# The second expert layer's index list: half of it added while the other half is still routed, 112 tile rows on GpSimd

## The chip, the cores and the metric

One core of a Trainium2 chip. Its engines run their own instruction streams and meet through semaphores: TensorE (PE), VectorE (DVE), ScalarE (ACT), GpSimd (POOL), and SyncE (SP), which issues most of the transfers. The metric is the device time of one launch in microseconds (us).

## The reference

The program is a small network of two blocks over 16 images of 128 channels and 32 x 32 pixels. A block normalises, runs a convolution-like mixer, and then a mixture of experts over the 16384 tokens. The part that matters here is the second mixture of experts, with 8 experts, the best 2 for each token, and room for C = 2560 tokens in each expert:

```
probs = softmax(xf @ gate_w.T);  topk_vals, topk_idx = top_k(probs, 2)
flat_e = topk_idx.reshape(N * K)
pos = cumsum(onehot(flat_e))[own row, flat_e] - 1      # place of an item in its expert's queue
keep = pos < C
buf = zeros(E, C + 1, D).at[flat_e, where(keep, pos, C)].set(xf[token_ids])
h = gelu(buf[:, :C] @ w1 + b1);  expert_out = h @ w2 + b2
out = sum over the two of expert_out[flat_e, pos] * weight * keep
```

## The kernel before

Tokens lie in SBUF as 128 blocks of 128 (`NBLK` = 128, 128 partitions by 128 blocks). Routing gives each of a token's two choices a slot, `expert * 2560 + place`, cut into a tile number (`row_tile`, slot // 128, 0 to 159) and a lane (`row_lane`, slot % 128). The experts then need the list the other way round: for each of the 160 tiles and 128 lanes, which token stands there. GpSimd gathers the tokens by that list (L707), TensorE, ScalarE and VectorE run the experts in groups of four tiles, and GpSimd scatters the results (L721).

The list is made without any scatter, by one-hot products. There are 256 items, `HOTS`, one for each block and choice, the first half's blocks first. For item `n`:

- ScalarE makes a 128 x 128 matrix `lanes[n % 8]` of signs, each column against the item's lane (L1327);
- VectorE makes a 128 x 160 tile row `tiles[n % 8]`: the token's number where the column is the item's tile, else 0 (L1866), a TENSOR_SCALAR with the operations `is_equal` and `mult` and two scalars for each partition;
- TensorE adds their product into the PSUM region `inverse` (L1086), 128 x 160, and counts it on `hot_done`. A float32 product appears as two records in the profile.

Both rings have 8 places (`ONE_HOT_RING`): item n waits for `hot_done` of item n - 8. When all 256 are added, VectorE copies the sum out (L1870), TensorE takes differences between neighbouring lanes in one product (L1090), and VectorE turns the result into `result_at` and `token_at` (L1872 to L1876), for which GpSimd's first gather waits (`norm4_ready`).

Ahead of it stands the routing, in two halves of 64 blocks. On VectorE the order is `router(0)`, `router(1)`, `route(GROUPS)`, `router(2)`, `router(3)`, `route(GROUPS + 1)`, and then the tile rows. `router` makes the norms' statistics (64 BATCH_NORM_STATS2, L1834, for a half) and finishes the logits; `route` picks the best two (L1575 to L1598), waits for the rank products, and works out the slots (L1607 to L1668). Its last instruction (L1668) counts on `slots_ready`: to 4 with the first half, to 5 with the second. On TensorE stand the router's transposes and logit products for eight turns, the first half's rank products (`ranks(GROUPS)`, L878 and L879) between them after six, then `ranks(GROUPS + 1)`, then the 256 products. On ScalarE stand the router's copies, `weights(GROUPS)`, more copies, `weights(GROUPS + 1)` (two Sigmoids, L1223 and L1224) and then the 256 lanes. GpSimd makes its constants after the first layer (L682 to L695) and then waits for the finished list.

The rank products write `gp[0]` and `gp[1]`; `inverse` lies in `gp[1]`, and `next_place` in `zp[0]`. `tp[0]` holds the router's transposed tokens until ScalarE has copied them (L1299).

The four waits that set the order are these:

```
pe.wait_ge(sem("ranks_read"), GROUPS + 2)          # TensorE, ahead of all 256 products
act.wait_ge(sem("slots_ready"), GROUPS + 2)        # ScalarE, ahead of all 256 lanes
route(GROUPS + 1)                                  # VectorE, ahead of all 256 tile rows
pool.wait_ge(sem("norm4_ready"), NBLK // TURN4 + 2)  # GpSimd, ahead of the gathers
```

Of the kernel before, what the change touches and what calls it, by code (L numbers as in the profile page):

```python
# [9 lines left out]
ALU = mybir.AluOpType  # L10
ACT = mybir.ActivationFunctionType
# [93 lines left out]
E8 = 8  # L105
# [4 lines left out]
GB = NBLK // 2  # L110
# [7 lines left out]
GROUPS = len(G_VISITS)  # L118
# [11 lines left out]
CT = CAP // P  # L130
# [2 lines left out]
TURN4 = 4 * KB  # L133
QT = 4
ONE_HOT_RING = 8
GATHERS_AHEAD = 4
FIN_RING = 4
FIN_SEMS = (("y_in0", CHUNKS + TAIL // 2), ("y_in1", TAIL // 2), ("yf_in0", 0), ("yf_in1", 0))
# [31 lines left out]
def metaformer(nc, x, se_w1, se_b1, se_w2, se_b2, down_w, gus, moe_wg, moe_w1, moe_w2, moe_w3, moe_b3,  # L170
               codebook, conv_bias, gate_w, ffn_w1, ffn_b1, ffn_w2, ffn_b2, out):
    hid = se_w1.shape[0]
    with ExitStack() as ctx:
        sems = {}

        def sem(name):
            if name not in sems:
                sems[name] = ctx.enter_context(nc.semaphore(name))
            return sems[name]
# [3 lines left out]
        tp = [ctx.enter_context(nc.psum_tensor(f"tp{i}", [P, 1024], F32)) for i in range(2)]  # L183
        zp = [ctx.enter_context(nc.psum_tensor(f"zp{i}", [P, 512], F32)) for i in range(2)]
        gp = [ctx.enter_context(nc.psum_tensor(f"gp{i}", [P, 512], F32)) for i in range(2)]
# [89 lines left out]
        lane_no = arena.take(P)  # L275
        cap_tile = arena.take(E8 * CT)
        row_value = arena.take(2, NBLK)
        row_lane, row_tile = arena.take(2, NBLK), arena.take(2, NBLK)
# [24 lines left out]
        assert arena.at <= front_end  # L303
        lanes = [arena.take(P) for _ in range(ONE_HOT_RING)]
        tiles = [arena.take(E8 * CT) for _ in range(ONE_HOT_RING)]
        quad_t = [arena.take(QT * P) for _ in range(2)]
# [33 lines left out]
        def rank_ps(r):  # L340
            return (tp[1][:, 0:512], tp[1][:, 512:1024]) if r == 2 else gp
# [11 lines left out]
        CHUNK_AT = {P_FIRST[g] + START[g] + CADENCE[g] * n: G_FIRST[g - 1] // KC + n  # L353
                    for g in (1, 2) for n in range(G_BLOCKS[g - 1] // KC)}

        inverse, next_place = gp[1][:, 0:E8 * CT], zp[0][:, 0:E8 * CT]
        UNUSED = 2 * TOKENS + 1
        HOTS = [(blk, k) for blk in range(NBLK) for k in range(2)]

# [205 lines left out]
        def _(pool):  # L565
            g = nc.gpsimd
            n = [0]
# [125 lines left out]
                            pattern=[[-1, P]], channel_multiplier=1).then_inc(sem("hot_const"), 1)  # L693
            pool.wait_ge(sem("x2_ready"), CHUNKS + TAIL)
            g.memset(quad_all, 0.0).then_inc(sem("hot_const"), 1)  # L695
            pool.wait_ge(sem("hot_const"), 3)

            per = CT // QT

            def gather(Q):  # L700

                m = Q % per
                if Q >= per:
                    pool.wait_ge(sem("quad_n_ready"), Q - per + 1)
                for q in range(QT):
                    tile = QT * Q + q
                    g.indirect_dma_start(quad_in[m][:, q, :], None, table,  # L707
                                         bass.IndirectOffsetOnAxis(ap=token_at[:, tile:tile + 1].bitcast(U32), axis=0)
                                         ).then_inc(sem(f"quad_in{m}"), 16)

            pool.wait_ge(sem("table_out"), 16 * (NBLK // TURN4 + 1))
            pool.wait_ge(sem("norm4_ready"), NBLK // TURN4 + 2)
            for Q in range(GATHERS_AHEAD):
                gather(Q)
            for Q in range(E8 * per):
                if Q + GATHERS_AHEAD < E8 * per:
                    gather(Q + GATHERS_AHEAD)
                pool.wait_ge(sem("yq_ready"), Q + 1)
# [6 lines left out]
        def _(pe):  # L725
            t = nc.tensor
# [141 lines left out]
            def ranks(r):  # L868

                pe.wait_ge(sem("picked"), r + 1)  # L870
                if r < 2:
                    pe.wait_ge(sem("g2_ready"), (40, 64)[r])
                    pe.wait_ge(sem("lg_ready"), (3, 6)[r])
                else:
                    pe.wait_ge(sem("ranks_read"), r)
                mask_r = e_tmp[:, 2].rearrange("p k e -> p (k e)")
                wide = E8 * (G_BLOCKS + (GB, GB))[r]
                t.matmul(rank_ps(r)[0][:, 0:wide], upper, mask_r[:, 0:wide], start=True, stop=True)  # L878
                t.matmul(rank_ps(r)[1][:, 0:wide], ones, mask_r[:, 0:wide], start=True, stop=True).then_inc(sem("ranked"), 1)  # L879
# [128 lines left out]
            def chunk_up(n, u):  # L1008

                if n >= 2:  # L1010
                    pe.wait_ge(sem("tnc4_ready"), n - 1)
                for k in range(KB):
                    m = t.transpose(tp[u][:, P * k:P * k + P], xt[:, KB * n + k, :], ident)
                m.then_inc(sem("x3_t_done"), 1)

            def chunk_logits(n, u):

                pe.wait_ge(sem("tnc4_ready"), n + 1)
                if n >= 2:
                    pe.wait_ge(sem("lg4_raw"), n - 1)  # L1020
                for k in range(KB):
                    m = t.matmul(zp[u][:, E8 * k:E8 * k + P], tnc4[u][:, k, :],
                                 gate_s.rearrange("p (a e) -> p a e", a=1).to_broadcast([P, P // E8, E8]), start=True, stop=True)
                m.then_inc(sem("lg4_done"), 1)

            def router(turn, last=False):
                chunk_up(2 * turn + 1, 1)
                chunk_logits(2 * turn, 0)
                if not last:
                    chunk_up(2 * turn + 2, 0)  # L1030
                chunk_logits(2 * turn + 1, 1)
# [4 lines left out]
            ranks(GROUPS)  # L1036
            for turn in range(EARLY, NBLK // KB // 2):
                router(turn, turn == NBLK // KB // 2 - 1)
            ranks(GROUPS + 1)


            per = CT // QT
# [37 lines left out]
                    quad_down(Q, u, s)  # L1080

            pe.wait_ge(sem("ranks_read"), GROUPS + 2)
            for n, (blk, k) in enumerate(HOTS):
                pe.wait_ge(sem("lane_ready"), n + 1)
                pe.wait_ge(sem("tile_ready"), n + 1)
                t.matmul(inverse, lanes[n % ONE_HOT_RING], tiles[n % ONE_HOT_RING], start=(n == 0), stop=(n == len(HOTS) - 1)  # L1086
                         ).then_inc(sem("hot_done"), 1)
            pe.wait_ge(sem("hot_const"), 2)
            pe.wait_ge(sem("norm4_ready"), NBLK // TURN4 + 1)
            t.matmul(next_place, next_less, here, start=True, stop=True).then_inc(sem("hot_done"), 1)  # L1090
# [21 lines left out]
        def _(act):  # L1112
            A = nc.scalar.activation
# [104 lines left out]
            def weights(r):  # L1218

                act.wait_ge(sem("gap"), r + 1)  # L1220
                first, blocks = (G_FIRST + (0, GB))[r], (G_BLOCKS + (GB, GB))[r]
                part = slice(first, first + blocks)
                A(weight[:, 0, part], top[:, 2, 0:blocks], ACT.Sigmoid)  # L1223
                A(weight[:, 1, part], top[:, 2, 0:blocks], ACT.Sigmoid, scale=-1.0).then_inc(sem("weighed"), 1)  # L1224
# [64 lines left out]
            for n in range(TAIL):  # L1289
                blk = G_FIRST[2] + KB * n  # L1290
# [16 lines left out]
            def router(turn, last=False):  # L1307
                chunk_out(2 * turn + 1, 1)
                logits_out(2 * turn, 0)
                if not last:  # L1310
                    chunk_out(2 * turn + 2, 0)
                logits_out(2 * turn + 1, 1)
# [3 lines left out]
            weights(GROUPS)  # L1316
            for turn in range(EARLY, NBLK // KB // 2):
                router(turn, turn == NBLK // KB // 2 - 1)
            weights(GROUPS + 1)


            act.wait_ge(sem("hot_const"), 1)
            act.wait_ge(sem("slots_ready"), GROUPS + 2)
            for n, (blk, k) in enumerate(HOTS):
                if n >= ONE_HOT_RING:
                    act.wait_ge(sem("hot_done"), n - ONE_HOT_RING + 1)
                A(lanes[n % ONE_HOT_RING], lane_no, ACT.Sign, bias=row_lane[:, k, blk:blk + 1], scale=-1.0  # L1327
                  ).then_inc(sem("lane_ready"), 1)

            per = CT // QT  # L1330

# [36 lines left out]
        def _(dve):  # L1368
# [423 lines left out]
            for turn in range(TAIL // 2):  # L1792
                o = Order(dve, sem("dve_sum"), turn, 4 + STAT_LINKS + RSQRT_LINKS, CHUNKS * SUM_LINKS)
                first = G_FIRST[2] + 2 * KB * turn
# [65 lines left out]


            dve.wait_ge(sem("hot_const"), 1)
            for n, (blk, k) in enumerate(HOTS):
                if n >= ONE_HOT_RING:
                    dve.wait_ge(sem("hot_done"), n - ONE_HOT_RING + 1)
                v.tensor_scalar(tiles[n % ONE_HOT_RING], cap_tile, row_tile[:, k, blk:blk + 1], row_value[:, k, blk:blk + 1],  # L1866
                                ALU.is_equal, ALU.mult).then_inc(sem("tile_ready"), 1)
# [93 lines left out]
```

## Time and profile before

| | |
|---|---|
| median of 3 runs | 2065.4 us (2060.53 to 2071.53) |
| profiled execution | 2059.78 us, span 2058.1 us |
| TensorE busy | 1702.7 us (83%) |
| VectorE busy | 1188.4 us (58%) |
| ScalarE busy | 783.5 us (38%) |
| GpSimd busy | 895.8 us (44%) |

The span is the time from the first to the last instruction in the profile; the execution's own time is 1.7 us longer. All times of rows are counted from the start of the span. A table of stretches has, after the length, the busy time of PE, PEld (TensorE's weight loads), DVE, ACT and POOL with the number of instructions in brackets, TensorE's granted clock as a share of 2.4 GHz, the mean share of the DMA engines, and GB/s. In a timeline, the bracket at the end of a row is the idle time before it and what ended it. In a table of groups, the busy time, the mean time of one in ns, and the idle time before them stand behind the bars.

### The profile page before, as it was taken

The numbers are of one execution on the slowest core, as the hardware profiler recorded it, in microseconds if no ns is written. First come the engines' busy times: TensorE is split into PE (matmuls) and PEld (weight loads), VectorE is DVE, ScalarE is ACT, GpSimd is POOL, SyncE is SP. The second block draws the span as 40 slices with busy tenths as digits, with TensorE's granted clock in tenths as the row PEclk, the third lists the DMA queues.
The fourth block names the chain that finished last, engine by engine and source line by source line (L and its number), as shares of the span: only waits on it lengthen the run. The fifth ranks groups of instructions, "written<-read, shape, count | busy, mean of one in ns | idle before, by whom it ended". The sixth has DMA issues, their size and how long they took to land.

```text
span 2058.1 us, 35965 instructions
## 1 busy us (share of the span) xinstructions
PE 1702.7 (83%) x10285; PEld 1472.0 (72%) x10285; DVE 1188.4 (58%) x4520; ACT 783.5 (38%) x1711; POOL 895.8 (44%) x939
## 2 busy tenths in 40 slices
PE   6898899899689998999999983886397888887833
PEld 5788788788578997999998873886395555555522
DVE  4377678677347544677768866569893211111167
ACT  4323333233235443455555542013394333333312
POOL 3000001444467777777754451000005777777710
PEclk8999999999899999999999996998698999999955
DMA  4267555765568885666666645652101222222177
GB/s 144 63 116 105 115 108 105 141 121 103 138 147 200 213 204 153 199 203 208 212 182 186 191 123 141 133 131 87 59 2 40 66 64 65 65 64 65 52 248 252
DMA packets 263908, 268.39 MB, mean 130 GB/s; under 512 B 69460, under 2 KB 232079, under 8 KB 262588
## 3 DMA queue, kind: packets, MB, share of 16 engines
q1 hardware_dynamic: 201532, 198.41, 39.4%
q0 software_dynamic: 28416, 55.89, 9.3%
q10 hardware_dynamic: 33792, 12.06, 2.2%
q8 instruction: 80, 1.31, 0.3%
q14 instruction: 88, 0.72, 0.1%
HBM read 167.37 MB, written 89.67 MB: 125 GB/s over the span
## 4 chain that ended last, share of the span: by engine, by line
PE 38%; POOL 20%; DVE 15%; issue 13%; DMA 10%; ACT 2%; DVEq 1%; SPq 1%; POOLq 0%; ACTq 0%
POOL arena L707 7%; POOL results L721 7%; PE tp L907 6%; DMA slots<-arena 5%; PE zp L765 5%; POOL slots L636 4%; PE tp L917 4%; PE gp L1086 4%; PE gp L929 3%; PE zp L929 3%; DMA out<-arena 3%; PE zp L917 2%; PE tp L845 2%; DVE arena L1714 1%; PE gp L896 1%
## 5 line engine op out<-in xcount | busy, mean ns | idle before, releaser
L636 POOL DMA_INDIRECT slots<-arena x256 | 254.1, 993 | 487.7 <-issue 402.9
L675 POOL DMA_INDIRECT results<-arena x304 | 303.8, 999 | 163.0 <-DVE arena L1699 82.7
L707 POOL DMA_INDIRECT arena<-table,arena x160 | 153.3, 958 | 348.2 <-DVE arena L1876 299.8
L765 PE MATMUL zp<-arena 128*128 128x256 f32 x1024 | 236.8, 385 | 10.3 <-ACT arena L1141 10.0
L907 PE MATMUL tp<-arena 128*128 128x256 f32 x912 | 222.1, 380 | 0.8 <-DMA arena<-in_L_ffn_b 0.8
L765 PEld LDWEIGHTS zp<-arena 128*128 128x128 f32 x1024 | 194.1, 193 | 37.4 <-ACT arena L1141 11.7
L1714 DVE SCALAR_TENSOR_TENSOR arena<-tp,arena 128x256 f32<-128x256 f32 x304 | 134.8, 480 | 120.9 <-PE tp L917 94.5
L1228 ACT ACTIVATE arena<-tp 128x512 f32<-128x512 f32 x152 | 90.9, 598 | 263.9 <-PE tp L907 261.7
L1341 ACT ACTIVATE arena<-tp,arena 128x512 f32<-128x512 f32 x160 | 109.9, 687 | 184.4 <-PE tp L1070 184.4
L721 POOL DMA_INDIRECT results<-arena x160 | 156.7, 979 | 49.8 <-issue 48.4
L1901 DVE TENSOR_TENSOR arena<-zp,arena 128x512 f32<-128x512 f32 x40 | 27.6, 691 | 258.9 <-PE zp L1057 258.9
L907 PEld LDWEIGHTS tp<-arena 128*128 128x128 f32 x912 | 162.0, 191 | 16.7 <-DMA arena<-in_L_ffn_b 1.1
L1057 PEld LDWEIGHTS zp<-arena 128*128 128x128 f32 x1280 | 153.2, 196 | 24.1 <-issue 24.1
L1070 PE MATMUL tp<-arena 128*128 128x512 f32 x320 | 168.5, 654 | 0.8 <-ACT arena L1334 0.8
L917 PE MATMUL tp<-arena 128*128 128x256 f32 x608 | 158.8, 384 | 5.8 <-DVE arena L1714 4.9
L1057 PE MATMUL zp<-arena 128*128 128x128 f32 x1280 | 152.1, 278 | 0.0
L1243 ACT ACTIVATE arena<-arena 128x128 f32<-128x128 f32 x304 | 134.0, 499 | 32.9 <-DMA arena<-slots 32.8
L929 PEld LDWEIGHTS gp<-arena 128*128 128x128 f32 x912 | 114.5, 194 | 7.2 <-issue 3.4
L929 PEld LDWEIGHTS zp<-arena 128*128 128x128 f32 x912 | 113.2, 192 | 6.6 <-issue 3.1
L929 PE MATMUL gp<-arena 128*128 x912 | 115.8, 277 | 0.6
L917 PEld LDWEIGHTS tp<-arena 128*128 128x128 f32 x608 | 104.3, 192 | 16.3 <-DVE arena L1714 6.9
L929 PE MATMUL zp<-arena 128*128 x912 | 114.8, 276 | 0.6
(289 smaller groups left out, 3166.8 us busy)
## 6 DMA issues: line engine op xcount, KB each, us to landing
arena<-in_L_ffn_W SPq DMA_DIRECT2D x304, 192.0 KB
arena<-results SPq DMA_DIRECT2D x56, 512.0 KB, 5.1
arena<-slots SPq DMA_DIRECT2D x152, 134.0 KB
arena<-taps SPq DMA_DIRECT2D x64, 224.0 KB, 4.6
table<-arena SPq DMA_DIRECT2D x4, 2144.0 KB
arena<-in_x SPq DMA_DIRECT2D x8, 1024.0 KB, 11.8
arena<-arena SPq DMA_DIRECT2D x128, 64.0 KB
arena<-in_x SPq DMA_DIRECT2D x16, 512.0 KB, 14.5
```

The costliest lines, as they stand in the source:

```text
L636: g.indirect_dma_start(slots[r], bass.IndirectOffsetOnAxis(ap=slot[:, k, blk:blk + 1].bitcast(U32), axis=0), rows[:, blk, :], None, bounds ...
L675: g.indirect_dma_start(results, bass.IndirectOffsetOnAxis(ap=row_at[:, q:q + 1].bitcast(U32), axis=0), y_tiles[:, q, :], None, bounds_chec ...
L707: g.indirect_dma_start(quad_in[m][:, q, :], None, table, bass.IndirectOffsetOnAxis(ap=token_at[:, tile:tile + 1].bitcast(U32), axis=0)).th ...
L721: g.indirect_dma_start(results, bass.IndirectOffsetOnAxis(ap=result_at[:, tile:tile + 1].bitcast(U32), axis=0), y_quad[Q % 2][:, q, :], No ...
L765: t.matmul(dst, wg[:, j, k, :], xs[c][:, :, k, 0:P], start=(k == 0), stop=False)
L907: m = t.matmul(h_ps[c], w13[:, p, 0, P * c:P * c + P], tok_t[u], start=True, stop=True)
L917: t.matmul(g_ps[c], w13[:, p, 1, P * c:P * c + P], tok_t[u], start=True, stop=True).then_inc(sem("g_done" if c < FC0 - 1 else "g_end"), 1)
L929: m = t.matmul(y_ps[u][:, P * q:P * q + P], act_h[u][:, c, P * q:P * q + P], m2_s[:, bass.ds(e, 1), c, :], start=(c == 0), stop=(c == FC0 ...
L1057: m = t.matmul(zp[u][:, P * q:P * q + P], hid_t[u][:, c, P * q:P * q + P], fw2[s][:, c, :], start=(c == 0), stop=(c == FC1 - 1))
L1070: t.matmul(tp[c // 2][:, 512 * (c % 2):512 * (c % 2) + 512], fw1[s][:, P * c:P * c + P], quad_t[u], start=True, stop=True).then_inc(sem("h ...
L1243: last = A(tok_n[T % 2][:, q, :], src[:, 0:P], ACT.Identity, bias=src[:, SHIFT:SHIFT + 1], scale=src[:, RSTD:RSTD + 1])
L1714: v.scalar_tensor_tensor(out=act_h[u][:, c, :], in0=g_ps[c], scalar=b3_s[:, bass.ds(e, 1), c:c + 1].rearrange("p a c -> p (a c)"), in1=act ...
```

## The change

- GpSimd makes the tile rows of items 0 to 111 (`POOL_HOTS`), from the moment at which the first half is routed (`slots_ready` 4); VectorE makes those of items 112 to 255, after the second half's routing as before.
- ScalarE makes lanes 0 to 63 (`HOTS_BEFORE_RANKS`) ahead of the second half's weights, lanes 64 to 127 behind them, and waits for the second half's slots only then.
- TensorE adds items 0 to 63 ahead of the second half's rank products and the others behind them. For an item below 112 it waits for GpSimd's count (`hot_const`), else for VectorE's (`tile_ready`).
- `inverse` lies in `tp[0]` instead of `gp[1]`.

The diff, in the order of the file: constants, places, GpSimd, TensorE, ScalarE, VectorE.

```
+HOT_CONSTS, POOL_HOTS, HOTS_BEFORE_RANKS = 3, 112, 64
...
-        inverse, next_place = gp[1][:, 0:E8 * CT], zp[0][:, 0:E8 * CT]
+        inverse, next_place = tp[0][:, 0:E8 * CT], zp[0][:, 0:E8 * CT]
...
-            pool.wait_ge(sem("hot_const"), 3)
+            pool.wait_ge(sem("hot_const"), HOT_CONSTS)
+
+            pool.wait_ge(sem("slots_ready"), GROUPS + 1)
+            for n, (blk, k) in enumerate(HOTS[0:POOL_HOTS]):
+                if n >= ONE_HOT_RING:
+                    pool.wait_ge(sem("hot_done"), n - ONE_HOT_RING + 1)
+                g.tensor_scalar(tiles[n % ONE_HOT_RING], cap_tile, row_tile[:, k, blk:blk + 1], row_value[:, k, blk:blk + 1],
+                                ALU.is_equal, ALU.mult).then_inc(sem("hot_const"), 1)
...
+            def add_hots(first, count):
+                for n in range(first, first + count):
+                    pe.wait_ge(sem("lane_ready"), n + 1)
+                    if n < POOL_HOTS:
+                        pe.wait_ge(sem("hot_const"), HOT_CONSTS + n + 1)
+                    else:
+                        pe.wait_ge(sem("tile_ready"), n - POOL_HOTS + 1)
+                    t.matmul(inverse, lanes[n % ONE_HOT_RING], tiles[n % ONE_HOT_RING], start=(n == 0),
+                             stop=(n == len(HOTS) - 1)).then_inc(sem("hot_done"), 1)
+
+            add_hots(0, HOTS_BEFORE_RANKS)
             ranks(GROUPS + 1)
+            add_hots(HOTS_BEFORE_RANKS, len(HOTS) - HOTS_BEFORE_RANKS)
...
             pe.wait_ge(sem("ranks_read"), GROUPS + 2)
-            for n, (blk, k) in enumerate(HOTS):
-                pe.wait_ge(sem("lane_ready"), n + 1)
-                pe.wait_ge(sem("tile_ready"), n + 1)
-                t.matmul(inverse, lanes[n % ONE_HOT_RING], tiles[n % ONE_HOT_RING], start=(n == 0), stop=(n == len(HOTS) - 1)
-                         ).then_inc(sem("hot_done"), 1)
...
+            def add_lanes(first, count):
+                for n in range(first, first + count):
+                    blk, k = HOTS[n]
+                    if n >= ONE_HOT_RING:
+                        act.wait_ge(sem("hot_done"), n - ONE_HOT_RING + 1)
+                    A(lanes[n % ONE_HOT_RING], lane_no, ACT.Sign, bias=row_lane[:, k, blk:blk + 1], scale=-1.0
+                      ).then_inc(sem("lane_ready"), 1)
+
+            act.wait_ge(sem("hot_const"), 1)
+            act.wait_ge(sem("slots_ready"), GROUPS + 1)
+            add_lanes(0, HOTS_BEFORE_RANKS)
             weights(GROUPS + 1)
-            act.wait_ge(sem("hot_const"), 1)
+            add_lanes(HOTS_BEFORE_RANKS, 2 * GB - HOTS_BEFORE_RANKS)
             act.wait_ge(sem("slots_ready"), GROUPS + 2)
-            for n, (blk, k) in enumerate(HOTS):
-                if n >= ONE_HOT_RING:
-                    act.wait_ge(sem("hot_done"), n - ONE_HOT_RING + 1)
-                A(lanes[n % ONE_HOT_RING], lane_no, ACT.Sign, bias=row_lane[:, k, blk:blk + 1], scale=-1.0
-                  ).then_inc(sem("lane_ready"), 1)
+            add_lanes(2 * GB, len(HOTS) - 2 * GB)
...
-            for n, (blk, k) in enumerate(HOTS):
+            for n, (blk, k) in list(enumerate(HOTS))[POOL_HOTS:]:
```

## Rows read from the trace of the kernel before

**Rows 1.** The chain that ended last, 1476 to 1555 us: start us, us, what

```profile
1475.85 0.24 DVE arena L1668
...
1476.67 75.78 PE gp L1086 x512
...
1552.47 0.34 DVE arena L1870
```

**Rows 2.** Stretches: length, busy PE, PEld, DVE, ACT, POOL, granted clock, DMA share, GB/s

```profile
1422.00:1458.00 36.00, 0.09 (x1) 0.00 (x0) 33.93 (x137) 0.61 (x3) 0.00 (x0) 0.56 0.29 122
1458.00:1462.00 4.00, 3.76 (x4) 1.17 (x4) 0.18 (x1) 0.02 (x1) 0.00 (x0) 0.50 0.00 0
...
1476.00:1480.00 4.00, 3.33 (x13) 3.37 (x13) 3.79 (x14) 3.83 (x13) 0.00 (x0) 0.50 0.01 4
...
1490.00:1552.00 62.00, 62.00 (x432) 62.00 (x430) 60.50 (x210) 61.84 (x212) 0.00 (x0) 1.00 0.01 1
```

**Rows 3.** Timeline, both rank products and the second half's routing: start us, us, engine, line

```profile
1410.33 1.12 PE L878 MATMUL gp<-arena 128*128 128x512 f32 x2 [0.31 <-DVE arena L1598]
1410.41 1.28 ACT L1223 ACT_TABLE_LOAD   x1
...
1411.29 1.02 PE L879 MATMUL gp<-arena 128*128 128x512 f32 x2
...
1426.16 0.23 DVE L1668 TENSOR_SCALAR arena<-arena 128x128 f32<-128x128 f32 x1
...
1457.50 0.68 DVE L1598 TENSOR_TENSOR arena<-arena 128x512 f32<-128x512 f32 x1
1457.62 0.26 ACT L1223 ACTIVATE arena<-arena 128x64 f32<-128x64 f32 x1 [35.27 <-DVE arena L1597]
...
1458.24 2.08 PE L878 MATMUL gp<-arena 128*128 128x512 f32 x2 [36.15 <-DVE arena L1598]
...
1460.10 1.92 PE L879 MATMUL gp<-arena 128*128 128x512 f32 x2
...
1462.06 1.53 DVE L1607 TENSOR_TENSOR_SCAN arena<-arena,gp 128x64 f32<-128x64 f32 x8 [3.87 <-PE gp L879]
```

**Rows 4.** Timeline of GpSimd from 1250 to 1560 us: start us, us, engine, line

```profile
1253.45 2.33 POOL L695 MEMSET arena<- 128x2680 f32 x1 [12.87 <-DVE arena L1731]
1555.58 1.02 POOL L707 DMA_INDIRECT arena<-table,arena  x1 [299.80 <-DVE arena L1876]
```

**Rows 5.** Groups of instructions by line, GpSimd, whole span: busy us, mean ns

```profile
L602 POOL TENSOR_SCALAR_AFFINE_SELECT arena<-arena 128x128 f32<-128x128 f32 x1 | 0.3, 292 | 0.1
...
L686 POOL IOTA arena<- 128x160 f32 x1 | 0.3, 262 | 0.0
```

**Rows 6.** Timeline, GpSimd beside VectorE, 1236 to 1254 us: start us, us, engine, line

```profile
1236.71 4.97 DVE L1731 TENSOR_TENSOR arena<-arena 128x1024 f32<-128x1024 f32 x4 [10.32 <-DMA arena<-results]
...
1238.01 1.34 POOL L689 TENSOR_SCALAR_AFFINE_SELECT arena<-arena 128x128 f32<-128x128 f32 x1
1239.49 1.08 POOL L692 TENSOR_SCALAR_AFFINE_SELECT arena<-arena 128x128 f32<-128x128 f32 x1
...
1248.51 4.87 DVE L1731 TENSOR_TENSOR arena<-arena 128x1024 f32<-128x1024 f32 x4
```

**Rows 7.** Groups of instructions by line, VectorE, 1426.4 to 1476.15 us

```profile
L1834 DVE BATCH_NORM_STATS2 arena<-arena 128x6 f32<-128x128 f32 x64 | 12.5, 278 | 0.0
...
L1576 DVE TENSOR_TENSOR arena<-arena 128x512 f32<-128x512 f32 x2 | 1.4, 692 | 0.1
...
L1575 DVE TENSOR_REDUCE arena<-arena 128x64 f32<-128x512 f32 x2 | 1.4, 686 | 0.1
...
L1846 DVE TENSOR_TENSOR arena<-arena 128x256 f32<-128x256 f32 x2 | 0.8, 425 | 0.1
...
L49 DVE SCALAR_TENSOR_TENSOR arena<-arena 128x32 f32<-128x32 f32 x6 | 1.1, 192 | 0.2
```

**Rows 8.** The page: the chain that ended last, by line, whole span

```profile
POOL arena L707 7%; POOL results L721 7%; PE tp L907 6%; DMA slots<-arena 5%; PE zp L765 5%; POOL slots L636 4%; PE tp L917 4%; PE gp L1086 4%; PE gp L929 3%; PE zp L929 3%; DMA out<-arena 3%; PE zp L917 2%; PE tp L845 2%; DVE arena L1714 1
```


## The prediction

> **What bounds the kernel now.** I read the chain that ended last around the change first [rows 1]. VectorE's last instruction of the second half's routing (L1668) ends at 1476.1 us, TensorE's 512 matmul records of L1086 (256 products of two each) follow without a break until 1552.45, and then come short VectorE steps around one matmul, and GpSimd's gathers from 1555.58 [rows 4]. Nothing else is in the chain there, so the 76 us of one-hot products lie on the path whole. Behind them the chain lies mainly on GpSimd's gathers and scatters, 7% of the span each [rows 8]: the work that follows starts when the list is ready and runs at its own pace. Every microsecond by which 1552.45 moves earlier should thus move the end by a microsecond.
>
> The stretches come next [rows 2]. At the full clock (granted 1.00, the level of 2.4 GHz) TensorE does 432 records in 62.0 us, 0.287 us per product, and ScalarE's 212 lanes in the same 62.0 us are 0.2925 apiece; I take 0.29 us per item. At granted 0.50 (1.2 GHz), where the products begin after a pause of 14.65 us, 13 records take 3.33 us: 0.51 us per item. The 256 items cost 75.78 us against 256 x 0.287 = 73.5, so the slow beginning costs 2.3 us. Ahead of them TensorE is idle: 0.09 us busy in 1422 to 1458, then four rank products.
>
> The timeline shows the room [rows 3]: the first half is routed at 1426.4, the second half's picks at 1458.2, its rank products take 1458.24 to 1462.0 at the low clock, and VectorE goes on at 1462.06 until 1476.1. The same four products of the first half, behind a busy TensorE, took 2.0 us (1410.33 to 1412.3). GpSimd does nothing from 1255.8 to 1555.58 [rows 4].
>
> **The change, part by part.** *Start.* Items 0 to 127 belong to the first half. ScalarE's lanes, GpSimd's tile rows and TensorE's products of items 0 to 63 can start at 1426.4, as nothing else is queued on the three then; the wait for the first half is behind them at once. Moving the sums to the bank pair `tp[0]` costs nothing: the router's last read of it is over by 1422 [rows 2]. Sign lanes ahead of Sigmoid: the one table load there stands ahead of the first half's Sigmoids (1410.41), none ahead of the second half's at 1457.62, and copies lay between the two [rows 3], so I charge 0; if Sign and Sigmoid did drive each other out, a load of 1.28 us would lie between lane 63 and the weights, which VectorE needs only after its ranks.
>
> *The price of a tile row on GpSimd (p)* is what the trace doesn't show: there is no two-operation TENSOR_SCALAR with two scalars per partition on it. Nearest rows [rows 5]: an iota that writes 128x160 takes 0.262 us, and an affine select that reads, compares, selects and writes 128x128 takes 0.292 where VectorE leaves it alone; at the same time per column, 160 columns are 0.365. Lower bound 0.26 (a pass that only writes), upper bound 0.73 (the comparison and the product each a pass of 0.365). I take 0.45: one instruction with one input and one output, so nearer to one pass, with something for the second operation and the two scalars.
>
> *What VectorE does to it.* Beside VectorE's additions of 128x1024 with both inputs in SBUF, the same affine select took 1.34 and 1.08 us instead of 0.29, and ended each time just after an addition did [rows 6]. So a GpSimd instruction that reads waits for such an addition to end. The additions themselves: four took 4.97 us with GpSimd beside them and 4.87 without, 0.05 us for each of the two meetings. Between 1426.4 and 1476.1 [rows 7], VectorE has 13 such instructions of 128x512 at 0.69 us (the row of L1576 stands for them), 6 of 128x256 at 0.42 (L1846) and 38 small ones near 0.19 (L49): 57 x 0.05 = 2.8 us of delay if each meets GpSimd, 45 of them (2.2 us) ahead of the rank products and 12 (0.6) behind. GpSimd runs freely beside the 64 statistics (12.5 us) and the reductions of L1575's kind (0.69 each).
>
> The Trainium skill (SBUF — State Buffer, "Who interferes with whom") says that the later of the two is blocked until the earlier's whole instruction is done. Our rows agree for GpSimd, but show VectorE delayed by only 0.05 us; what the rule would cost if it held for VectorE too is the second rival below.
>
> *The walk with p = 0.45.* To the picks, now at 1458.2 + 2.2 = 1460.4: free stretches 12.5 + 4 x 0.69 = 15.2 us, 34 tile rows; one for each of the 14 large additions; 10.8 us of small work, 24 at most. That is 72, so the 64 are done before the picks and the rank products are not held up, though the margin is only 8. They run on a TensorE that has been working: 2.1 us in place of 3.8, done at 1462.5. VectorE's remaining 14.0 + 0.6 us end at 1477.1. GpSimd, 8 tile rows ahead by its ring and held there meanwhile, makes 5 beside the large additions and 10.5/0.45 = 23 in the rest: 100 at 1477.1, the last 12 by 1482.5. Then VectorE's 144 tile rows, at 144 x 0.29 = 41.8 us, end the products at 1524.3. Gain 1552.45 - 1524.3 = 28.1 us, of which the 2.3 of slow beginning and the 1.7 of faster rank products are part, less 2.8 of delay.
>
> *With the bounds.* p = 0.26: GpSimd is never last, the walk ends at 1477.0 + 41.8 = 1518.8, gain 33.7. p = 0.73: only 47 rows by the picks, 17 more at 0.73 put the rank products 12.4 us late (done 1474.9); VectorE ends at 1489.5 with GpSimd at 92, the other 20 take until 1504.1, the products end at 1545.9, gain 6.5. By the same walk the gain is zero at p = 0.80 and -10 us at 0.93.
>
> [...]
>
> *Added waits, and who stands behind them.* TensorE's wait for tile row 64 has the rank products behind it, and VectorE's routing behind those: the price is in the walk with 0.73. ScalarE's 64 lanes stand ahead of the second half's weights, which VectorE needs only after its ranks. GpSimd's gathers stand behind its 112 rows and need the finished list anyway. The table's writes, which the gathers also wait for, leave the DMA engines idle from well before the new end of the list (share 0.01 in 1490 to 1552, and 0.00 already in 1458 to 1462) [rows 2]: nothing is late next.
>
> **The rivals.** *Slower: a tile row on GpSimd costs 0.93 us or more.* Place: the wait of TensorE for GpSimd's rows, ahead of the rank products and of item 112. For it: 1.08 and 1.34 us beside VectorE [rows 6]. Against: those met additions of 1.22 us; here the largest are 0.69 and a third of the time is free. At 1.0 us each, 1426.4 + 112 + 2.1 + 41.8 = 1582.3: 30 us lost, 2090 us. *VectorE held for whole GpSimd instructions:* 57 meetings at half a row (0.23) are 13 us, all of it on the routing; it ends near 1487, the products near 1532 with some rows left over: gain 20, 2040 us. Against it are the 0.05 us. *TensorE stays at 1.2 GHz while GpSimd feeds it:* its items come every 0.45 us, so it pauses; at 0.51 each, 112 items and the rank products at 3.8 us end at 1426.8 + 57.1 + 3.8 = 1487.7, then 2.3 + 41.8: 1531.8, gain 20.6, 2039 us. For it: 0.50 to 0.56 wherever TensorE was idle. Against: at 0.51 it would be busy all the time, and in the products that lifted the clock. *No difference:* p between 0.68 and 0.93, where what GpSimd makes early is paid back in late rank products.
>
> **How the numbers follow.** The profiled execution took 2059.78 us (span 2058.1 and 1.7 around it), 5.6 below the median of 2065.4 and a little under the lowest run, 2060.53. 2059.8 - 28.1 = 2031.7; as the median lies higher, I add half the difference: 2034. Chances: the walk with p up to 0.68: 0.62; VectorE held: 0.11; low clock: 0.09; no difference: 0.10; slower: 0.08. Half a per cent (10 us) is what a measurement here can tell from none; so faster 0.82, same 0.10, slower 0.08. The range starts at the gain of 33.7 with 3 us for the runs' own spread, 2023, and reaches to p = 0.73 (2053.3) with the same 2.8: 2056. It holds the walk and the two middle rivals.
>
> **What would show it.** Right: GpSimd rows from 1426.4 with starts 0.4 to 0.6 us apart, long only beside two-input VectorE work; rank products near 1460 and about 2 us long; VectorE's routing over near 1477; 144 VectorE rows after it, and the products ending near 1524. Wrong: rank products well after VectorE's L1598, VectorE instructions of L1576's kind much longer than 0.69, a clock of 0.5 between 1430 and 1475, or VectorE waiting for product 105 after its routing for more than 10 us.

## The result, and the profile after

The changed kernel took 2084.7 us (median of 10 runs) against 2065.9 us for the kernel before (10 runs): a ratio of 1.0099 on record, 95% interval 1.0077 to 1.012 (the two medians alone give 1.0091). By the medians it is slower by 18.8 us; the forecast was 2034 us, from a walk that gained 28.1. The two profiled executions have spans of 2088.1 and 2058.1 us, 30.0 apart; as the ten executions of the kernel before lie between 2058.17 and 2073.18, one pair of them is no measure of the loss.

The chain of the changed kernel (start us, us, what) has GpSimd's tile rows (L703) where the one-hot products stood alone in [rows 1]; lines after L356 have moved, L1055 is now the product of L1086, L1888 the tile row of L1866, L1690 the last instruction of a half's routing (L1668).

```profile
1425.37 67.93 POOL arena L703 x73
...
1528.75 0.87 PE tp L1055 x2
1529.63 42.26 PE tp L1055 x290
1575.00 1.07 POOL arena L715
```

GpSimd starts at 1425.37, as soon as the first half is routed, as forecast. The chain names 73 of its rows, to 1493.3, and from there mostly products of 0.87 us that lie end to end until 1529.63. But these products only keep GpSimd's pace, as the next view shows. Behind them the products run for 42.26 us without a break, also as forecast (41.8), and the gathers begin 3.1 us after, as in [rows 4]. The new thing is the length of the first part. GpSimd's line by itself, with least, median and largest duration in ns, and below it what its engine waited for (us, times):

```profile
L703 POOL TENSOR_SCALAR arena<-arena x112: 887/894/1398, 1425.4 to 1528.6; 128x160 f32<-128x160 f32 x112
...
  DVE arena L1690: 172.6, 1
```

GpSimd waited once, for the first half's routing ahead of row 0, and never for a product: its 104.1 us of rows fill the time from 1425.37 to 1529.5. So the ring of eight did not hold it, and TensorE was not the pace. A tile row costs GpSimd 0.887 us at least and 0.894 in the median: 112 of them are 104.1 us of busy time, 0.93 on the mean, as some beside VectorE's work are longer. The prediction had 0.45 and an upper bound of 0.73. The stretches (columns as in [rows 2]) show that it is not VectorE that keeps GpSimd:

```profile
1422.00:1458.00 36.00, 28.79 (x66) 16.56 (x66) 34.09 (x131) 15.58 (x41) 32.63 (x35) 0.55 0.29 123
1458.00:1490.00 32.00, 31.09 (x76) 18.09 (x76) 3.86 (x13) 13.99 (x37) 32.00 (x36) 0.54 0.00 1
1500.00:1529.00 29.00, 28.11 (x65) 16.24 (x66) 4.92 (x18) 13.05 (x33) 29.00 (x34) 0.50 0.00 1
1529.00:1572.00 43.00, 42.86 (x292) 42.24 (x292) 39.62 (x140) 41.06 (x139) 0.48 (x1) 0.97 0.00 1
```

In 1458 to 1490 and in 1500 to 1529, where VectorE is mostly idle (3.86 of 32 us, 4.92 of 29), GpSimd makes 36 and 34 rows, 0.89 and 0.85 us apiece (a row cut by the edge of a stretch counts in it), without a pause. TensorE's granted clock is 0.50 to 0.55 in the three stretches in which GpSimd feeds it (0.50 is 1.2 GHz), and 0.97 in the last one. Its busy time looks full there too (31.09 of 32 us), but the ends of its records are modelled; at the same granted 0.50 an item took 0.51 us in [rows 2].

VectorE's own rows, the counterpart of [rows 3], show what was late because of it:

```profile
1424.95 0.23 DVE L1690 TENSOR_SCALAR arena<-arena 128x128 f32<-128x128 f32 x1
...
1459.75 0.68 DVE L1620 TENSOR_TENSOR arena<-arena 128x512 f32<-128x512 f32 x1
1488.47 1.53 DVE L1629 TENSOR_TENSOR_SCAN arena<-arena,gp 128x64 f32<-128x64 f32 x8 [28.03 <-PE gp L887]
...
1502.90 0.26 DVE L1690 TENSOR_SCALAR arena<-arena 128x128 f32<-128x128 f32 x1
1524.48 0.36 DVE L1888 TENSOR_SCALAR arena<-arena 128x160 f32<-128x160 f32 x1 [21.31 <-PE tp L1055]
```

The second half's picks end at 1460.43, near the walk's 1460.4, though the first half was routed 1.2 us earlier in this execution, so they took 1.2 us longer than in the walk. But VectorE then waits 28.03 us for its rank products, which stand behind item 63, and after its routing (1503.2) another 21.31 us for the 105th product (item 104) before it may make its own first row, as the ring lets item 112 begin only then. From the end of the first half's routing to the end of the products it is 1425.2 to 1571.9, 146.7 us, against 1426.4 to 1552.45, 126.1 us, before [rows 1, 3]: 20.6 us more, against 18.8 between the medians.

### The profile page after: what moved, and what is told of

The parts are those of the page before. It is cut to its first block, busy times and chain, and to the rows that moved or that the text cites. A ratio compares the mean times of both kernels' runs of the same rounds, so it can differ in the third digit from the quotient of the medians.

```text
span 2088.1 us, 35967 instructions
## 1 busy us (share of the span) xinstructions
PE 1751.1 (84%) x10285; PEld 1486.0 (71%) x10285; DVE 1159.4 (56%) x4408; ACT 795.1 (38%) x1711; POOL 1001.7 (48%) x1051
## 4 chain that ended last, share of the span: by engine, by line
PE 37%; POOL 22%; issue 13%; DVE 13%; DMA 11%; ACT 2%; DVEq 1%; SPq 1%; POOLq 0%; ACTq 0%
POOL results L729 6%; POOL arena L715 6%; PE tp L915 5%; POOL slots L637 5%; PE zp L773 5%; DMA slots<-arena 4%; PE tp L1055 4%; DMA out<-arena 3%; PE tp L925 3%; POOL arena L703 3%; PE gp L937 3%; PE zp L937 3%; PE zp L925 2%; PE tp L853 1%; DVE arena L1736 1%
## 5 line engine op out<-in xcount | busy, mean ns | idle before, releaser
L715 POOL DMA_INDIRECT arena<-table,arena x160 | 153.2, 958 | 94.0 <-issue 48.4
L703 POOL TENSOR_SCALAR arena<-arena 128x160 f32<-128x160 f32 x112 | 104.1, 943 | 172.6 <-DVE arena L1690 172.6
L915 PEld LDWEIGHTS tp<-arena 128*128 128x128 f32 x912 | 162.0, 191 | 17.9 <-DMA arena<-in_L_ffn_b 2.3
L1091 PE MATMUL tp<-arena 128*128 128x512 f32 x320 | 162.7, 635 | 0.8 <-ACT arena L1356 0.8
L1259 ACT ACTIVATE arena<-arena 128x128 f32<-128x128 f32 x304 | 134.0, 499 | 34.6 <-DMA arena<-slots 34.5
L1055 PE MATMUL tp<-arena 128*128 128x160 f32 x512 | 135.0, 402 | 13.7 <-POOL arena L703 7.9
L1055 PEld LDWEIGHTS tp<-arena 128*128 128x128 f32 x512 | 95.8, 240 | 53.2 <-ACT arena L1341 44.6
```

The costliest lines, as they stand in the source:

```text
L703: g.tensor_scalar(tiles[n % ONE_HOT_RING], cap_tile, row_tile[:, k, blk:blk + 1], row_value[:, k, blk:blk + 1], ALU.is_equal, ALU.mult).th ...
L715: g.indirect_dma_start(quad_in[m][:, q, :], None, table, bass.IndirectOffsetOnAxis(ap=token_at[:, tile:tile + 1].bitcast(U32), axis=0)).th ...
L915: m = t.matmul(h_ps[c], w13[:, p, 0, P * c:P * c + P], tok_t[u], start=True, stop=True)
L1091: t.matmul(tp[c // 2][:, 512 * (c % 2):512 * (c % 2) + 512], fw1[s][:, P * c:P * c + P], quad_t[u], start=True, stop=True).then_inc(sem("h ...
```

## The experiments

After the result the theory was this. **A**: a tile row costs GpSimd 0.89 us by its own form, and nothing else in the forecast was wrong. The rivals: **B**, waiting for VectorE makes the 0.89; **C**, TensorE at 1.2 GHz paces GpSimd through the ring of eight; **D**, the late rank products make the loss.

**What the form costs alone.** Two kernels are the kernel before with instructions of other forms added in GpSimd's idle stretch, into scratch that nothing reads:

```
+            forms = [
+                (4, lambda q: g.tensor_scalar(to(q, wide), at(wide), first, other, ALU.is_equal, ALU.mult)),
+                (4, lambda q: g.tensor_scalar(to(q, wide), at(wide), first, None, ALU.is_equal)),
...
+            for turns, form in forms:
+                for again in range(2):
+                    for q in range(turns):
+                        last = form(q)
+                    last.then_inc(sem("probe_own"), 1)
```

> The kernel before, with 8 (or 4) instructions of each of eleven forms added on GpSimd in its idle stretch behind L695, into scratch that nothing reads, while VectorE works on the convolution with one input in SBUF and one in PSUM. Theory A, a tile row costs GpSimd about 0.89 us by its own form: the two-operation form with two scalars per partition on 128x160 has a pitch of 0.85 to 0.92 us here too, with no VectorE instruction of two SBUF inputs and no TensorE product beside it; the other forms say which part makes it: if the scalars per partition do, the same operations with immediates drop to 0.3 to 0.5; if the columns do, 320 columns are near 1.7 and 80 near 0.45; if a fixed part does, 80 and 320 columns differ little. Rival B, waiting for VectorE makes it: the same form is at 0.35 to 0.55 here. Rival C, TensorE at 1.2 GHz paces GpSimd through the ring of eight: also 0.35 to 0.55 here. The time of the kernel stays that of before, 2059 to 2072 us, as GpSimd waits there anyway.

The groups of the first (busy us, mean ns). L706 is the form of the tile row, L707 one comparison with a scalar per partition, L708 and L709 the same two with immediates, L710 (mult, add) with two scalars per partition, L711 one product, L712 and L713 the tile row's form with 320 and 80 columns, L715 a copy, L716 an affine select:

```profile
L706 POOL TENSOR_SCALAR arena<-arena 128x160 f32<-128x160 f32 x8 | 7.2, 901 | 0.2
L708 POOL TENSOR_SCALAR arena<-arena 128x160 f32<-128x160 f32 x8 | 6.0, 747 | 0.6
L712 POOL TENSOR_SCALAR arena<-arena 128x320 f32<-128x320 f32 x4 | 5.7, 1430 | 0.2
L711 POOL TENSOR_SCALAR arena<-arena 128x160 f32<-128x160 f32 x8 | 5.3, 682 | 0.2
L707 POOL TENSOR_SCALAR arena<-arena 128x160 f32<-128x160 f32 x8 | 5.3, 681 | 0.2
...
L713 POOL TENSOR_SCALAR arena<-arena 128x80 f32<-128x80 f32 x8 | 4.9, 631 | 0.2
L709 POOL TENSOR_SCALAR arena<-arena 128x160 f32<-128x160 f32 x8 | 4.9, 607 | 0.5
L710 POOL TENSOR_SCALAR arena<-arena 128x160 f32<-128x160 f32 x8 | 3.7, 473 | 0.2
...
L716 POOL TENSOR_SCALAR_AFFINE_SELECT arena<-arena 128x160 f32<-128x160 f32 x8 | 2.3, 318 | 0.4 <-POOL arena L715 0.2
L715 POOL COPY arena<-arena 128x160 f32<-128x160 f32 x8 | 2.2, 316 | 0.1
```

The tile row's form takes 0.901 us here, with no ring to wait for and TensorE idle, so rival C falls. Its eight instructions (1254.2 to 1261.5) ran beside the end of VectorE's statistics and the small instructions behind them, until 1259.3, and not beside the convolution as the expectation said. That they were not what made the 0.90 is seen from the second kernel below, where (mult, is_equal) has the same 0.900 from 1266.4 to 1273.6 with VectorE idle until 1273.5, and from the change itself, with 0.89 in the 28 us in which VectorE waits. Rival B falls too. The scalars per partition make the smaller part: with immediates, that is constants in the instruction, it is still 0.747. The columns make most: 1.430 us for 320, 0.901 for 160, 0.631 for 80, that is 3.3 ns a column and some 0.36 us fixed. And a copy or an affine select of the same 160 columns takes 0.32, which is about what the forecast had extrapolated from [rows 5].

> As m1_forms, with other forms in GpSimd's idle stretch. There the form of the tile row had 0.89 us (320 columns 1.43, 80 columns 0.63), one comparison 0.68, and multiply and add with the same two scalars 0.47. Theory A1, a comparison is what is dear: the pairs (subtract, mult), (add, mult) and (mult, add) stay at 0.45 to 0.5, (is_ge, mult) and (mult, is_equal) are at 0.85 to 0.95. Theory A2, only the pair (mult, add) has a short path and every other pair a long one: (subtract, mult) and (add, mult) are at 0.7 to 0.95 too. With columns: 320 columns of (mult, add) at 0.47 + 160 x 0.7 to 1.7 ns = 0.6 to 0.75; 40 columns of the tile row's form at 0.49 to 0.51 if the 3.35 ns per column and the 0.37 fixed hold. Time as before.

In the second, L707 is (subtract, mult), L708 (mult, is_equal), L709 (is_ge, mult), L710 (add, mult), L711 and L712 (mult, add) with 320 and 80 columns, L713 the tile row's form with 40 columns:

```profile
L707 POOL TENSOR_SCALAR arena<-arena 128x160 f32<-128x160 f32 x8 | 7.1, 901 | 0.2
L709 POOL TENSOR_SCALAR arena<-arena 128x160 f32<-128x160 f32 x8 | 7.1, 900 | 0.2
L708 POOL TENSOR_SCALAR arena<-arena 128x160 f32<-128x160 f32 x8 | 7.1, 900 | 0.2
...
L713 POOL TENSOR_SCALAR arena<-arena 128x40 f32<-128x40 f32 x8 | 3.8, 498 | 0.2
L710 POOL TENSOR_SCALAR arena<-arena 128x160 f32<-128x160 f32 x8 | 3.7, 471 | 0.2
...
L712 POOL TENSOR_SCALAR arena<-arena 128x80 f32<-128x80 f32 x8 | 3.1, 408 | 0.2
L711 POOL TENSOR_SCALAR arena<-arena 128x320 f32<-128x320 f32 x4 | 2.4, 608 | 0.2
```

Neither A1 nor A2 holds as put: the comparisons are dear (0.900) but so is (subtract, mult) with 0.901, while (add, mult) is as cheap as (mult, add), 0.471 and 0.473. With (mult, add) 320 columns cost 0.608 and 80 cost 0.408, 0.8 ns a column. So on this engine the two cheap pairs that were tried run at a quarter of the time per column of the dear ones. Which rule picks the pairs is not settled by these, and why stays open; one product alone (0.682) is dearer than product and sum together.

**Fewer rows, and rank products that are not late.** Three kernels change two constants of the change:

```
-HOT_CONSTS, POOL_HOTS, HOTS_BEFORE_RANKS = 3, 112, 64
+HOT_CONSTS, POOL_HOTS, HOTS_BEFORE_RANKS = 3, 52, 32     # and 80, 32; and 112, 32
```

> The change with 52 rows by GpSimd and 32 items ahead of the rank products. Theory A at 0.93 us a row beside the routing: 32 rows by 1455, before the picks at 1459.8; 52 rows by 1473.8, before VectorE's routing ends near 1478; then 204 x 0.29 = 59.2 us, the products end near 1538 against 1551.2 for before on the same count: ratio to before 0.9935 (0.991 to 0.996), some 2052 us. Rivals B and C, in which rows and products hinder each other as soon as they run side by side: VectorE's routing ends after 1485 and the ratio is 0.998 or more.

> The change with 80 rows by GpSimd and 32 items ahead of the rank products. Theory A: 80 rows take until 1425.4 + 32 x 0.93 + 48 x 0.90 = 1498.4, then 176 x 0.29 = 51.0: the products end near 1550, the ratio to before is 0.999 (0.996 to 1.002). If the late rank products, not the price of the later rows, made the loss of the change, this one keeps the gain of the kernel with 52 rows: 0.9935.

> The change with its 112 rows, but only 32 items ahead of the rank products, which then come near 1460 and not 1486. Theory A, GpSimd's rows alone set the end: 1425.4 + 104 + 41.8, the same end near 1571 and a ratio to before of 1.009 (1.006 to 1.013), as the change has; VectorE only waits longer for item 105 (some 45 us instead of 21). Rival D, the late rank products cost 25 us: the ratio falls to 0.998.

Measured ratios to the kernel before: 0.9932 with 52 rows (0.9911 to 0.9953), 1.0012 with 80 (0.9995 to 1.0029), 1.0096 with 112 (1.0073 to 1.0118), each within what A gave; the medians are 2048.6, 2064.4 and 2081.8 us against 2060.8. So 52 rows gain, 80 make no difference that can be told, and 112 lose. The timeline of VectorE in the three, that with 52 rows first, then 80, then 112 (start us, us, line; L1620 ends the picks, L1629 follows the rank products, L1690 ends the routing, L1888 is its own tile row, L1892 the copy behind the products):

```profile
1461.30 0.68 DVE L1620 TENSOR_TENSOR arena<-arena 128x512 f32<-128x512 f32 x1
1465.85 1.53 DVE L1629 TENSOR_TENSOR_SCAN arena<-arena,gp 128x64 f32<-128x64 f32 x8 [3.87 <-PE gp L887]
...
1480.56 0.23 DVE L1690 TENSOR_SCALAR arena<-arena 128x128 f32<-128x128 f32 x1
1480.82 3.38 DVE L1888 TENSOR_SCALAR arena<-arena 128x160 f32<-128x160 f32 x12
...
1541.34 0.33 DVE L1892 COPY arena<-tp 128x160 f32<-128x160 f32 x1 [1.98 <-PE tp L1055]
```

```profile
1477.37 0.23 DVE L1690 TENSOR_SCALAR arena<-arena 128x128 f32<-128x128 f32 x1
1494.34 0.36 DVE L1888 TENSOR_SCALAR arena<-arena 128x160 f32<-128x160 f32 x1 [16.75 <-PE tp L1055]
...
1551.60 0.32 DVE L1892 COPY arena<-tp 128x160 f32<-128x160 f32 x1 [1.97 <-PE tp L1055]
```

```profile
1459.22 1.53 DVE L1629 TENSOR_TENSOR_SCAN arena<-arena,gp 128x64 f32<-128x64 f32 x8 [3.88 <-PE gp L887]
...
1474.59 0.23 DVE L1690 TENSOR_SCALAR arena<-arena 128x128 f32<-128x128 f32 x1
1519.77 1.16 DVE L1888 TENSOR_SCALAR arena<-arena 128x160 f32<-128x160 f32 x2 [44.96 <-PE tp L1055]
```

With 52 rows VectorE goes from its routing to its tile rows without a pause, and the rank products follow the picks at once (the idle time of 3.87 us before the scan is that of [rows 3]). With 112 rows and only 32 items ahead of them the rank products are in time too (3.88), so VectorE's routing ends 54.8 us after the first half's and not 78.0 as in the change; but then it waits 44.96 us for GpSimd instead of 21.31, from the routing to the products' end it is 148.4 us against 146.7, and the kernel is as slow as the change. Rival D falls: the late rank products cost nothing of their own, they lay beside GpSimd's rows.

**The price alone put right.** The change as it is, but each GpSimd row is made with the cheap pair of operations. These rows are zero, so the list is not the reference's; it is replaced by a fixed one, and the outputs differ from the reference's:

```
-                g.tensor_scalar(tiles[n % ONE_HOT_RING], cap_tile, row_tile[:, k, blk:blk + 1], row_value[:, k, blk:blk + 1],
-                                ALU.is_equal, ALU.mult).then_inc(sem("hot_const"), 1)
+                g.tensor_scalar(tiles[n % ONE_HOT_RING], cap_tile, idle[:, 1:2], idle[:, 1:2],
+                                ALU.mult, ALU.add).then_inc(sem("hot_const"), 1)
...
-            o.link(v.tensor_scalar(result_at.bitcast(I32), here, -1.0, None, ALU.add))
+            o.link(v.tensor_scalar(result_at.bitcast(I32), fixed, -1.0, None, ALU.add))
```

> The change as it is, 112 rows and 64 items ahead of the rank products, but each GpSimd row is made by (mult, add) with zeros, 0.47 us and not 0.89, with the same operands' shapes; the rows of those items are zero and the list behind them is replaced by a fixed one, so the list and what follows from it are not the reference's. Theory A (the price of one row was the only wrong term of the forecast): the walk of the forecast with 0.47 to 0.50 gives rank products near 1460, VectorE's routing over near 1478, the last row near 1484 to 1488, the products' end near 1527 against 1551 of before, ratio 0.988 (0.985 to 0.991). Rival B, VectorE is held for GpSimd's whole instructions: routing over after 1486, ratio 0.990 to 0.993. Rival C, TensorE stays at 1.2 GHz and 0.51 us an item is the pace: GpSimd's last row after 1486 with pauses in its rows, products' end near 1532, ratio 0.991.

The ratio is 0.9856 (0.9831 to 0.9881), 2036.3 against 2065.8 us: a gain of 29.4 us, where the walk with 0.45 had 28.1. GpSimd's line by itself (least, median, largest ns), VectorE's rows behind it and two stretches (columns as in [rows 2]) of this kernel:

```profile
L705 POOL TENSOR_SCALAR arena<-arena x112: 473/484/1019, 1430.2 to 1490.7; 128x160 f32<-128x160 f32 x112
```

```profile
1469.44 1.53 DVE L1631 TENSOR_TENSOR_SCAN arena<-arena,gp 128x64 f32<-128x64 f32 x8 [5.00 <-PE gp L889]
...
1488.58 42.11 DVE L1890 TENSOR_SCALAR arena<-arena 128x160 f32<-128x160 f32 x144 [3.74 <-PE tp L1057]
1532.67 0.33 DVE L1894 COPY arena<-tp 128x160 f32<-128x160 f32 x1 [1.97 <-PE tp L1057]
```

```profile
1422.00:1458.00 36.00, 28.98 (x142) 21.30 (x140) 33.85 (x138) 24.27 (x64) 27.78 (x55) 0.91 0.26 108
...
1476.00:1484.00 8.00, 6.57 (x28) 3.99 (x28) 7.38 (x20) 5.49 (x14) 8.00 (x15) 1.00 0.00 1
```

A row has a median of 0.484 us, and 0.54 on the mean of the 112 (61.0 us from the first to the last). The products are over at 1532.65, 102.6 us after the first half's routing (1430.0 here), 23.5 us sooner than before, where some 24 were expected with 0.47 to 0.50. From the change to this kernel it is 44.1 us (146.7 to 102.6), by the price of a row alone. Where the other 6 us of the gain over before lie is open: in the two profiled executions it is some 506 us from the products' end to the end of the span, here as before, and the gathers and scatters, which go by the fixed list here, were not tried by themselves. TensorE's granted clock is 0.91 and 1.00 in these stretches, so rival C falls here too; VectorE's routing is over at 1484.85, 54.8 us after the first half's, nearer to A than to B (1478 and 1486 are 52.6 and 60.6 us after the 1425.4 from which the expectations count), so rival B does not show either. The rank products came 1.6 us after the picks' end and took 3.4 us, hence the 5.00 us of VectorE's wait for them against 3.87 before. So A holds for the price; smaller errors of the forecast are named below.

**A version that beats both.** ScalarE has time beside the lanes, so it makes every second of the first 80 tile rows by two activations; 48 items stand ahead of the rank products:

```
-HOT_CONSTS, POOL_HOTS, HOTS_BEFORE_RANKS = 3, 112, 64
+HOT_CONSTS, POOL_HOTS, HOTS_BEFORE_RANKS = 4, 80, 48
...
-            for n, (blk, k) in enumerate(HOTS[0:POOL_HOTS]):
+            for n, (blk, k) in list(enumerate(HOTS[0:POOL_HOTS]))[::2]:
...
+                    if n < POOL_HOTS and n % 2 == 0:
+                        there, which = HOTS[n + 1]
+                        A(away[n // 2 % 2], cap_tile, ACT.Abs, bias=row_tile[:, which, there:there + 1], scale=-1.0
+                          ).then_inc(sem("away"), 1)
...
+                    if n < POOL_HOTS and n % 2:
+                        act.wait_ge(sem("away"), n // 2 + 1)
+                        A(tiles[n % ONE_HOT_RING], away[n // 2 % 2], ACT.Relu, bias=row_value[:, k, blk:blk + 1],
+                          scale=less_value[:, k, blk:blk + 1])
```

> A version for speed: of the first 80 items GpSimd makes the even tile rows by the form of the change, ScalarE the odd ones by two activations (|tile - column|, then the positive part of value - value x that), 48 items stand ahead of the rank products, VectorE makes 176 rows. By prices: ScalarE 4 x 0.29 to 0.33 us for a pair, 1.16 to 1.32, GpSimd 0.93 for its one; 24 pairs by 1425.4 + 28 to 32 = 1457, before the picks; 40 pairs by 1472 to 1479; VectorE's routing over near 1479; 176 x 0.29 = 51: products' end near 1530 to 1532, ratio to before 0.990 (0.988 to 0.993), about 8 us below the kernel with 52 rows. If ScalarE waits for its own results (0.4 us each pair more), pairs take 1.7 us, 40 of them until 1494, and the gain over before is about 6 us: ratio 0.997.

The ratio is 0.989 (0.9868 to 0.9911), 2044.7 against 2065.8 us, within what was expected: a gain of 21.1 us, where 52 rows alone had gained 12.2 over their own runs of before. GpSimd's line now waits for products (its engine sits idle 10.2 us in 16 pieces for L1061), and VectorE, in its timeline, starts its rows (L1902) as its routing ends (L1704):

```profile
L708 POOL TENSOR_SCALAR arena<-arena x40: 887/902/1443, 1423.8 to 1472.9; 128x160 f32<-128x160 f32 x40
...
  PE tp L1061: 10.2, 16
```

```profile
1475.29 0.23 DVE L1704 TENSOR_SCALAR arena<-arena 128x128 f32<-128x128 f32 x1
1475.56 1.22 DVE L1902 TENSOR_SCALAR arena<-arena 128x160 f32<-128x160 f32 x4
...
1530.49 0.32 DVE L1906 COPY arena<-tp 128x160 f32<-128x160 f32 x1 [1.98 <-PE tp L1061]
```

ScalarE is the pace of the first 80 items, with a pair each 1.31 us (that is how far GpSimd's rows start apart from the twelfth on; ScalarE is busy for all of 1424 to 1455), and when the routing ends VectorE makes its first rows without a wait.

## Why the prediction was wrong

Point by point, in the order of the prediction:

- *The products lie on the path whole, and what is behind them moves with them*: borne out by the medians. The time from the first half's routing to the products' end grew by 20.6 us and the median by 18.8; with 52 rows it is -11.5 (114.6 us against 126.1) and -12.2. Single profiles do not show it as closely: from the products' end to the end of the span it is 506 us before and 516 after.
- *GpSimd, ScalarE and TensorE are free at 1426.4*: right, GpSimd began 0.19 us after the first half's last instruction (1425.18 to 1425.37).
- *The price of a tile row on GpSimd*: this step failed, and it made the forecast wrong. It was taken as 0.45 us and bounded by 0.73; it is 0.89 by itself and 0.93 on the mean of the 112. The bound came from two passes of an affine select's 0.365, but a comparison and a product with scalars take 0.901 us for 160 columns, 3.3 ns for each, where the affine select takes 0.318 in all. An extrapolation from one kind of instruction to another of the same engine was called a bound. The term is off by (0.93 - 0.45) x 112 = 54 us of GpSimd's time; from the 28.1 us forecast to the 20.6 lost it is 48.7, as at 0.45 the rows would not have been the last thing all the way. With the price brought down to 0.48 the products ended 23.5 us sooner than before; that the whole gain of 29.4 comes so near to the 28.1 is in part luck, as 6 us of it have no known place.
- *The walk itself*: near at the price it was made for (102.6 us from routing to products' end at 0.48, against its 97.9 at 0.45), and a second step that failed at its upper bound. With 0.73 it has 92 rows made by 1489.5: the 64, the ring's eight, 5 beside additions and some 14 more. But 1426.4 to 1489.5 hold only 86 rows of 0.73, as a GpSimd that TensorE waits for is not eight ahead. Counting rows simply, 1426.4 + 112 p + 41.8 is 1550.0 at 0.73, a gain of 2.5 and not 6.5; it is 1552.45 at p = 0.75, not 0.80; and at 0.93 it loses 19.9 us, where the walk said 10. The change lost 20.6 on that count.
- *The rank products at 2.1 us instead of 3.8, on a TensorE that has been working*: not seen. They kept VectorE waiting 3.87 us with 52 rows, as before the change, and took 3.4 us with the cheap rows.
- *No table load between the lanes and the weights*: right. The Sigmoids begin at 1479.29, behind lane 63 (1478.98), with no load between them.
- *VectorE is delayed by 0.05 us a meeting, 2.2 us ahead of the rank products and 0.6 behind*: of the right kind and somewhat low ahead of the products: from the end of the first half's routing to the start of the last of the picks it is 34.6 us against 31.1, from the scan to the routing's end 14.7 against 14.0: 3.5 and 0.7 us more. VectorE's rows after, the counterpart of [rows 7], show 0.808 us in the mean against 0.692 for the most delayed of the large forms, and 0.329 against 0.207 for a small one (L91), with a GpSimd instruction of 0.89 beside them:

```profile
L1599 DVE TENSOR_TENSOR arena<-arena 128x512 f32<-128x512 f32 x2 | 1.6, 808 | 0.1
...
L91 DVE TENSOR_TENSOR arena<-arena 128x32 f32<-128x32 f32 x2 | 0.7, 329 | 0.0
```

The rule of the Trainium skill (SBUF — State Buffer, "Who interferes with whom"), by which the later of the two waits for the earlier's whole instruction, would have delays of up to 0.89 us here; the largest in the change are near 0.2 us, so VectorE was never held that long, and the second rival fell with it.

- *GpSimd against VectorE*: the Trainium skill (GPSIMD Engine Reference, "Engine selection") has GpSimd about twice as slow as VectorE for elementwise work with two inputs and roughly at line rate with one. The tile row has one input tensor and two scalars per partition, and it took 0.89 us against VectorE's pace of 0.29, three times as long; the measurement decides.
- *The rivals*: the slower one, with its place and its price of 0.93 us, is what happened; it was given 0.08. Its reason was another, though: it took the price from waits beside VectorE, and the row costs 0.89 by itself. TensorE did stay at 1.2 GHz while GpSimd fed it, as the third rival said, but it was not the pace: at 0.51 us an item it had time.

## What to carry to other kernels

An engine's price for an instruction is to be measured in the form in which it will run: on GpSimd the same 160 columns cost 0.32 us as a copy, and 0.47 or 0.90 as a TENSOR_SCALAR, by its pair of operations. An idle stretch of a kernel that exists is a cheap place to do it, before the work is moved. And where two engines share a list, the share follows from the slower one's price and the room beside the other's work: in the kernel with 52 rows these were over after 51.5 us, 2.5 us ahead of the routing's end. Every row beyond what the routing holds costs 0.93 - 0.29 = 0.64 us: from 80 to 112 rows the time from the first half's routing to the products' end goes from 127.9 to 148.4 us, 0.64 for each row.

## What the runs showed of the hardware

- On GpSimd, TENSOR_SCALAR of 128x160 in float32 with two scalars per partition takes 0.47 us with (mult, add) or (add, mult), 0.90 with (is_equal, mult), (is_ge, mult), (mult, is_equal) or (subtract, mult); one operation alone (is_equal or mult) with one scalar per partition takes 0.68, more than (mult, add).
- The dear pairs cost 3.3 ns a column and 0.36 us fixed (0.498, 0.631, 0.901, 1.430 us for 40, 80, 160, 320 columns), the cheap pair 0.8 ns and 0.34 (0.408, 0.473, 0.608 for 80, 160, 320).
- VectorE's TENSOR_TENSOR instructions with both inputs in SBUF became some 0.12 us longer on the mean with GpSimd's 0.89 us rows beside them (0.808 against 0.692 us for 128x512, 0.329 against 0.207 for 128x32).
